# Input layouts prepared on the host, a deeper first-stage pipeline and a second gate buffer in a graph-LSTM kernel

### What is the reference?

```python
# x: (64, 128, 128) as (batch B, time T, feature D); adj: (128, 128)
h = relu(einsum('ts,bsh->bth', adj, x @ Wg0 + bg0))
h = relu(einsum('ts,bsh->bth', adj, h @ Wg1 + bg1))
for p in 1, 2, 3, 4:                       # windows of p steps along t
    wins = h[:, :nw*p, :].reshape(B*nw, p, H)
    last = lstm_last(Wih[p-1], Whh[p-1], bih[p-1], bhh[p-1], wins)
    h[:, p-1::p, :] = last                 # the last step of each window is overwritten
x = layernorm(x + h)
# second part: A_hat = normalised(adj + I), two linear layers with batch norm
hid = relu(batchnorm(A_hat @ x @ W1.T + b1))
o = batchnorm(hid @ W2.T + b2)
out = layernorm(x + o)
```

### Which lines change?

The host now passes x and takes out with time first, the weights transposed, adj together with its transpose, and all small vectors as one array of columns. The kernel loads these directly and no longer turns them. x has three slots, and its first chunk is issued first, from ScalarE's queue; the LSTM weights are loaded and split by GpSimd as the chunks go on. AGG1 has two banks and two buffers and runs two iterations ahead of H1, so that CELL moves from 5 to 6. The gates of p = 1 have two sets of buffers. The inverse square root of the degrees is computed by GpSimd. The first LSTM inputs are issued in two portions, before the last two CELLs. The diff, cut to its core:

```diff
+X_SLOTS = 3
...
-        xs = [gnn1.tile(f"xs{k}", [128, NB, D]) for k in range(SLOTS)]
-        agg1 = gnn1.tile("agg1", [128, COLS])
+        xs = [gnn1.tile(f"xs{k}", [128, NB, D]) for k in range(X_SLOTS)]
+        agg1 = [gnn1.tile(f"agg1{k}", [128, COLS]) for k in range(SLOTS)]
...
-        p1_gate = {g: gnn1.tile(f"p1_gate{g}", [128, COLS]) for g in P1_GATES}
+        p1_gate = [{g: space.tile(f"p1_gate{k}{g}", [128, COLS]) for g in P1_GATES} for k, space in enumerate((gnn1, gnn1_more))]
...
-        AGG1, H1, Z2, H2, CELL = 0, 1, 2, 3, 5
+        AGG1, H1, Z2, H2, CELL = 0, 2, 3, 4, 6
-        h2_bank, z2_bank, h1_bank, agg1_bank, spare = bank[NG:NG + 5]
-        WEIGHTS_AT = {2: 0, 4: 1, 5: 2, 6: 3, 7: 4, 8: 5, 9: 6}
+        h2_bank, z2_bank, h1_bank = bank[NG:NG + 3]
+        agg1_bank = bank[NG + 3:NG + 3 + SLOTS]
...
         def sp_gnn1(sp):
-            sp.dma_start(adj_sb[:, :], adj).then_inc(adj_in, 16)
-            load_x(0)
-            sp.dma_start(bg1_row[:, :], bg1.rearrange("(o d) -> o d", o=1)).then_inc(wg_in, 16)
-            sp.dma_start(wg0[:, :], Wg0).then_inc(wg_in, 16)
-            sp.dma_start(wg1[:, :], Wg1).then_inc(wg_in, 16)
-            load_x(1)
-            load_lstm_weights(sp, 0)
-            for c in range(SLOTS, CHUNKS):
-                sp.wait_ge(agg1_made, c - SLOTS + 1)
-                load_x(c)
+            sp.dma_start(adjT[:, :], adj[1]).then_inc(adjT_in, 16)
+            sp.dma_start(wg0[:, :], Wg0).then_inc(wg0_in, 16)
+            for c in range(1, X_SLOTS):
+                load_x(sp, c)
+            sp.dma_start(bg1_all[:, 0, :], bg1.rearrange("(o d) -> o d", o=1).to_broadcast([128, D])).then_inc(bg1_in, 16)
+            for c in range(X_SLOTS, CHUNKS):
+                sp.wait_ge(agg1_made, c - X_SLOTS + 1)
+                load_x(sp, c)
...
         def pool_gnn1(pool):
-            for n in range(VECTORS_BY_ACT, len(VECTORS)):
-                load_vector(pool, n, rows_by_pool)
-            pool.dma_start(w1_nat[:, :, :], W1.rearrange("(n h) d -> h n d", n=HALVES)).then_inc(small_in, 16)
-            pool.dma_start(w2_nat[:, :, :], W2.rearrange("o (n h) -> o n h", n=HALVES)).then_inc(small_in, 16)
-            for n in range(1, len(GROUPS)):
-                load_lstm_weights(pool, n)
+            pool.wait_ge(agg1_made, 1)
+            load_lstm_weights(pool, 0)
+            pool.wait_ge(half_made, 1)
+            pool.wait_ge(dve_prep, 6)
+            nc.gpsimd.tensor_tensor(degs[:, 5:6], degs[:, 4:5], minus_half[:, 0:1], ALU.pow).then_inc(degs_root_out, 1)
+            for n, (p, k) in enumerate(GROUPS):
+                pool.wait_ge(agg1_made, 4 + n)
+                if n + 1 < len(GROUPS):
+                    load_lstm_weights(pool, n + 1)
+                else:
+                    pool.dma_start(w1T[:, :, :], W1.rearrange("d (n h) -> d n h", n=HALVES)).then_inc(small_in, 16)
+                    pool.dma_start(w2T[:, :, :], W2.rearrange("(n h) o -> h n o", n=HALVES)).then_inc(small_in, 16)
+                pool.wait_ge(w_in[n], 16)
+                nc.gpsimd.tensor_copy(w_hi[p][k][:, :, :], w_nat[n][:, :, :]).then_inc(prep_hi, 1)
+                pool.wait_ge(prep_hi, n + 1)
+                nc.gpsimd.tensor_tensor(w_lo[p][k][:, :, :], w_nat[n][:, :, :], w_hi[p][k][:, :, :].bitcast(F32),
+                                        ALU.subtract).then_inc(prep_lo, 1)
...
         def pe_gnn1
-            pe_busy_small(4)
-            pe.wait_ge(adj_in, 16)
-            pe.wait_ge(ident_made, 1)
-            nc.tensor.transpose(bank[0][:, 0:T], adj_sb[:, :], ident[:, :])
-            pe.wait_ge(dve_prep, 1)
-            nc.tensor.transpose(bank[0][:, 256:384], a_norm[:, :], ident[:, :]).then_inc(prep_made, 1)
-            pe_busy_small(2)
-            pe.wait_ge(act_prep, 1)
+            pe_busy_small(8)
+            pe.wait_ge(adjT_in, 16)
+            nc.tensor.matmul(bank[1][:, 0:T], ones[:, :], adjT[:, :], start=True, stop=True).then_inc(row_sums_made, 1)
...
                 c = at_chunk(j, CELL)
-                    need(pe, p1_gates_out, c * NG)
                     pe.wait_ge(h2_lo_out, c + 1)
-                    for g in P1_GATES:
+                    if c == 0:
+                        pe.wait_ge(prep_lo, 1)
+                    for n, g in enumerate(P1_GATES):
                         ps = gate_bank[g][:, :]
+                        if c > 0:
+                            pe.wait_ge(p1_gates_out, (c - 1) * NG + n + 1)
...
                 early(j)
-                if j in WEIGHTS_AT:
-                    weight_group(WEIGHTS_AT[j])
...
-                if j == CHUNKS + CELL - 1:
-                    before_last_cell()
+                before_cell(j - CELL)
                 iteration(j)
...
         def act_gnn1(act):
-            for n in range(VECTORS_BY_ACT):
-                load_vector(act, n, rows_by_act)
+            load_x(act, 0)
+            act.dma_start(adj_sb[:, :], adj[0]).then_inc(adj_in, 16)
+            act.dma_start(cols[:, :], vectors).then_inc(cols_in, 16)
+            act.dma_start(wg1[:, :], Wg1).then_inc(wg1_in, 16)
...
-                    need(act, p1_state_made, lstm)
+                    need(act, p1_state_made, lstm + 1 - SLOTS)
...
-        def pe_first_inputs(pe):
-            pe_inputs(pe, 0, 0, 0)
+        def pe_first_inputs(pe, c):
+            if c == CHUNKS - 2:
+                pe_inputs(pe, 0, 0, 0, slice(0, 2))
+            if c == CHUNKS - 1:
+                pe_inputs(pe, 0, 0, 0, slice(2, 3))
```

More of the change, by code:

```diff
@@ L107, with build @@
 KB = 1024
-def build(nc, x, adj, Wg0, bg0, Wg1, bg1, Wih, Whh, bih, bhh, W1, b1, g1, be1, W2, b2, g2, be2, out):
-    x_v = x.rearrange("b t d -> t b d")
-    out_v = out.rearrange("b t d -> t b d")
+def build(nc, x, adj, Wg0, Wg1, bg1, vectors, Wih, Whh, W1, W2, out):
+    x_v = x
+    out_v = out
     with ExitStack() as kept:
@@ L120, in build @@
         gnn_start = SB_END - GNN - LSTM_A - LSTM_B
-        whole = Space(nc, SB_START, gnn_start - SB_START)
+        whole = Space(nc, SB_START, gnn_start - 8 * KB - SB_START)
         gnn1 = Space(nc, gnn_start, GNN)
         gnn2 = Space(nc, gnn_start, GNN)
+        hh_start = gnn_start - 8 * KB
+        gnn1_more = Space(nc, hh_start, 8 * KB)
+        hh_space = Space(nc, hh_start, 8 * KB)
         work_a = Space(nc, gnn_start + GNN, LSTM_A)
@@ L156, in build @@
         NG = len(P1_GATES)
-        p1_gate = {g: gnn1.tile(f"p1_gate{g}", [128, COLS]) for g in P1_GATES}
-        p1_cell, p1_cell_tanh, p1_state = (gnn1.tile(n, [128, COLS]) for n in ("p1_cell", "p1_cell_tanh", "p1_state"))
+        p1_gate = [{g: space.tile(f"p1_gate{k}{g}", [128, COLS]) for g in P1_GATES} for k, space in enumerate((gnn1, gnn1_more))]
+        p1_cell, p1_cell_tanh = (gnn1.tile(n, [128, COLS]) for n in ("p1_cell", "p1_cell_tanh"))
+        p1_state = gnn1_more.tile("p1_state", [128, COLS])
         w_hi, w_lo = [[] for _ in range(SKIPS)], [[] for _ in range(SKIPS)]
@@ L182, in build @@
         xr = [whole.tile(f"xr{k}", [128, NB, D]) for k in range(SLOTS)]
-        hh = [whole.tile(f"hh{k}", [128, HALVES, COLS]) for k in range(SLOTS)]
+        hh = [hh_space.tile(f"hh{k}", [128, HALVES, COLS]) for k in range(SLOTS)]
         agg2 = [hh[k][:, 0, :] for k in range(SLOTS)]
@@ L195, in build @@
         broot, brs, scale, mshift, shift = (whole.tile(n, [128, 3, 1]) for n in ("broot", "brs", "scale", "mshift", "shift"))
-        adj_in, wg_in, small_in = sem("adj_in"), sem("wg_in"), sem("small_in")
-        rows_by_act, rows_by_pool = sem("rows_by_act"), sem("rows_by_pool")
+        adj_in, wg0_in, wg1_in, small_in = sem("adj_in"), sem("wg0_in"), sem("wg1_in"), sem("small_in")
+        adjT_in, bg1_in, cols_in = sem("adjT_in"), sem("bg1_in"), sem("cols_in")
         w_in = [sem(f"w_in{n}") for n in range(len(GROUPS))]
         ident_zero, ident_made, ones_made = sem("ident_zero"), sem("ident_made"), sem("ones_made")
[L201 to L204, removed]
+        prep_hi, prep_lo = sem("prep_hi"), sem("prep_lo")
+        dve_prep = sem("dve_prep")
+        row_sums_made, bias_made, degs_root_out, half_turned = (
+            sem(n) for n in ("row_sums_made", "bias_made", "degs_root_out", "half_turned"))
+        x_in = [sem(f"x_in{k}") for k in range(X_SLOTS)]
         agg1_made, agg1_out = sem("agg1_made"), sem("agg1_out")
@@ L252, in build @@
[L252 to L256, removed]
-        def sp_gnn1(sp):
-            def load_x(c):
-                sp.dma_start(xs[c % SLOTS][:, :, :], x_v[:, c * NB:(c + 1) * NB, :]).then_inc(x_in[c % SLOTS], 16)
-            sp.dma_start(adj_sb[:, :], adj).then_inc(adj_in, 16)
-            load_x(0)
-            sp.dma_start(bg1_row[:, :], bg1.rearrange("(o d) -> o d", o=1)).then_inc(wg_in, 16)
-            sp.dma_start(wg0[:, :], Wg0).then_inc(wg_in, 16)
-            sp.dma_start(wg1[:, :], Wg1).then_inc(wg_in, 16)
-            load_x(1)
-            load_lstm_weights(sp, 0)
-            for c in range(SLOTS, CHUNKS):
```

(152 more changed lines are left out.)

28 lines of the change are left out of this document (4 added, 24 removed).

### Where does the old version spend its time?

One profiled execution on the slowest core, in us unless ns is written; L12 is line 12 of the kernel. 1 busy time (PEld: TensorE's weight loads), 2 busy tenths in 40 slices (PEclk: granted clock), 3 DMA queues, 4 the chain that ended last, 5 costly groups with the idle time before them and its releaser, 6 DMA issues.

```text
span 442.0 us, 6070 instructions
## 1 busy us (share of the span) xinstructions
PE 421.0 (95%) x2038; PEld 326.6 (74%) x2038; DVE 350.4 (79%) x784; ACT 309.0 (70%) x573; POOL 76.2 (17%) x156
## 2 busy tenths in 40 slices
PE   7899999998999999999999999999979999999992
PEld 6788888876778888999998888777856665444772
DVE  3359988899797797878787666899969997688886
ACT  3476677776686668576766555755689996884586
POOL 8000000000000000000000000224657750000662
PEclk8999999999999999999999999999999999999998
DMA  7410111200000000000000000001102310000255
GB/s 221 132 47 28 46 49 49 71 1 0 0 2 1 0 1 0 1 0 1 1 0 2 0 0 1 1 24 35 38 26 75 94 48 0 0 1 0 64 153 167
DMA packets 27144, 15.28 MB, mean 35 GB/s; under 512 B 1155, under 2 KB 26666, under 8 KB 27114
## 3 DMA queue, kind: packets, MB, share of 16 engines
q1 hardware_dynamic: 26306, 13.05, 10.2%
q0 software_dynamic: 736, 1.84, 1.3%
q10 hardware_dynamic: 72, 0.02, 0.0%
HBM read 10.70 MB, written 4.19 MB: 34 GB/s over the span
## 4 chain that ended last, share of the span: by engine, by line
PE 70%; ACT 13%; DVE 12%; issue 2%; DMA 1%; POOL 1%; DVEq 0%; ACTq 0%; POOLq 0%
PE bank L573 8%; PE bank L575 8%; PE bank L574 8%; PE bank L906 6%; PE bank L585 5%; PE bank L587 5%; PE bank L586 5%; ACT hid L963 4%; ACT x L791 3%; PE bank L368 3%; PE bank L363 3%; PE bank L357 3%; PE bank L374 3%; PE bank L920 3%; PE bank L910 2%
## 5 line engine op out<-in xcount | busy, mean ns | idle before, releaser
L626 ACT ACTIVATE gate<-bank,gate_bias 128x512 f32<-128x512 f32 (+1 forms) x182 | 114.5, 668 | 50.5 <-PE bank L587 50.5
L573 PE MATMUL bank<-H_hi,w_hi 128*128 128x512 f32 (+1 forms) x182 | 71.0, 390 | 2.9 <-ACT p_gate L415 1.3
L575 PE MATMUL bank<-H_hi,w_lo 128*128 128x512 f32 (+1 forms) x182 | 70.6, 388 | 0.0
L574 PE MATMUL bank<-H_lo,w_hi 128*128 128x512 f32 (+1 forms) x182 | 70.5, 388 | 0.0
L833 POOL TENSOR_TENSOR h_sum<-H_hi,H_lo 128x512 f32<-128x512 f32 x16 | 21.5, 1350 | 281.0 <-DVE H_lo L688 273.7
L656 DVE TENSOR_TENSOR cell_in<-gate,gate 128x512 f32<-128x512 f32 (+1 forms) x32 | 21.5, 671 | 35.9 <-ACT gate L626 35.9
L585 PE MATMUL bank<-state_hi,w_hi 128*128 128x512 f32 (+1 forms) x128 | 49.0, 383 | 0.3 <-DVE state_lo L688 0.3
L587 PE MATMUL bank<-state_hi,w_lo 128*128 128x512 f32 (+1 forms) x128 | 48.8, 381 | 0.0
L586 PE MATMUL bank<-state_lo,w_hi 128*128 128x512 f32 (+1 forms) x128 | 48.7, 381 | 0.0
L632 ACT ACTIVATE cell_tanh<-cell 128x512 f32<-128x512 f32 (+1 forms) x50 | 30.5, 610 | 19.9 <-DVE cell L666 18.1
L573 PEld LDWEIGHTS bank<-H_hi,w_hi 128*128 128x128 f32 x182 | 34.2, 188 | 10.7 <-ACT p_gate L415 1.7
(11 more groups left out here) (137 smaller groups left out, 853.4 us busy)
## 6 DMA issues: line engine op xcount, KB each, us to landing
xs<-in_x_dram SPq DMA_DIRECT2D x16, 256.0 KB, 2.8
xr<-in_x_dram SPq DMA_DIRECT2D x16, 256.0 KB, 2.8
out_dram<-normed SPq DMA_DIRECT2D x16, 256.0 KB, 2.3
w_nat<-in_L_gnn_Wih_dram POOLq DMA_DIRECT2D x3, 256.0 KB, 4.7
w_nat<-in_L_gnn_Whh_dram POOLq DMA_DIRECT2D x3, 256.0 KB, 4.8
w_nat<-in_L_gnn_Wih_dram SPq DMA_DIRECT2D x1, 256.0 KB, 3.9
w_nat<-in_L_gnn_W_dram POOLq DMA_DIRECT2D x2, 128.0 KB, 3.1
wg<-in_L_gnn_Wg_dram SPq DMA_DIRECT2D x2, 64.0 KB
```

The source lines that it names most:

```text
L573: nc.tensor.matmul(ps, w_hi[p - 1][0][:, g, :], in_hi, start=True, stop=False)
L574: nc.tensor.matmul(ps, w_hi[p - 1][0][:, g, :], in_lo, start=False, stop=False)
L575: last = nc.tensor.matmul(ps, w_lo[p - 1][0][:, g, :], in_hi, start=False, stop=step == 0)
L626: nc.scalar.activation(gate[x][g][:, 0:n], gate_bank_of(x, g)[:, 0:n], FUNCS[g], bias=gate_bias[:, j:j + 1]).then_inc(gates_out[x], 1)
```

### How long did it take before?

| quantity | value |
|---|---|
| time, median of 3 runs | 443.07 us (442.27 to 443.78) |
| the profiled execution | 443.91 us, span 442.0 us |
| PE busy | 421.0 us (95%) |
| DVE busy | 350.4 us (79%) |
| ACT busy | 309.0 us (70%) |
| POOL busy | 76.2 us (17%) |
| chain that ended last | PE 70%, ACT 13%, DVE 12%, issue 2%, DMA 1%, POOL 1% |

### Faster or slower?

Run time went down by 1.2%.

The changed kernel takes 437.81 us (median of 4 runs, 437.17 to 438.17) where the kernel before takes 442.67 us in the same series; the ratio is 0.9884, with a 95% interval of 0.9869 to 0.99. That is 4.9 us faster. The forecast was 433.8 us with a range of 430.5 to 437.5: right in its direction, and about twice as large as what came.

The account below looks back on a forecast made before the run. The prediction took TensorE to bound the kernel where the change acts, after an opening in which it starves. Transposes 2.2 us plus opening 7.5 us less contention 0.4 us gave 9.3 us, so 433.8 us, range 430.5 to 437.5.

Parts of the forecast that it names:

- TensorE bounds the middle of the stage: First cell matmul at 24.81 us to about 93 us: the chain of waits lies on TensorE without a gap.
- a transpose removed is worth its length (2.2 us): After 24.81 us: five weight groups lose their 0.44 us transposes on TensorE, 2.2 us saved.
- the opening gives 7.5 us: Before the first cell: start at 18.2 us, comparing with 17.3 after credit for one aggregation, against 24.8; 7.5 us saved.
- The start of the first aggregation: Opening: estimated at 3.5 us instead of 4.58 us, since adjT and x arrive ready to use.
- The 13.2 us of products: Opening, ahead of the first cell: 11 products of 0.89 us and 4 weight products of 0.86 us on TensorE.
- 1.5 us of losses: Opening: 1.5 us added to the products for latency and the lower clock.
- The sum: Whole kernel: 2.2 + 7.5 - 0.4 = 9.3 us saved, so 433.8 us.
- 0.89 us because one more aggregation is done: Opening: one more aggregation already behind the first cell, so 18.2 us compares with 17.3.
- contention with GpSimd costs about 0.4 us: Weight splits on GpSimd beside VectorE's work: contention may cost about 0.4 us.
- the tail only shifts: End of the first stage: VectorE's tail, which ended at 114.56 us, shifts with TensorE.
- the second gate set does not shorten it: Tail: VectorE still waits 0.77 us for the tanh in each cell, which the second gate buffer does not shorten.
- The way to the other side: Late weights hold the first cell to about 27 us, VectorE paces at 6 us per chunk: 445 us; slower given 0.03.

### Why was the prediction right in direction and too large?

**What the measured gain is made of.** Most of it comes from the opening of the first stage, the next part from the weights. In the traces, the first gate matmul is 3.47 us earlier (24.81 to 21.34 us). Five weight transposes of 0.44 us that TensorE no longer does give 2.2 us, and GpSimd's split of the weights takes 0.95 us of that back. The part of the weights is shown by a run: with only the weights' layout changed in the kernel before, the time fell from 443.05 to 440.75 us; the first gate matmul was 0.6 us earlier there. The rest of the opening is seen in the traces alone, and no run separated the small vectors, the square root and adj; the trace of before shows 1.45 us of waiting for the vectors there, and then two products at a granted clock of 0.50, 1.71 and 1.65 us instead of 0.86 and 0.89 us. The last state of the first stage is 5.30 us earlier, and the whole traces differ by 6.4 us, 1.5 us more than the medians. The traced execution of before was 1.2 us above its median. Which stage holds that excess stays open, as only one execution of before was traced.

**That TensorE bounds the middle of the stage, and that a transpose removed is worth its length (2.2 us): right.** The period fell from 6.08 to 5.63 us, in the changed kernel and with the weights' layout alone.

**That the opening gives 7.5 us, with the first gate matmul at 18.2 us: this is the step that failed. The opening gave 3.47 us, and the first gate matmul came at 21.34 us.** It was wrong in three places.

1. The start of the first aggregation was put at 3.5 us, when adjT and x land; it is at 4.92 us. The diff doubled the warming matmuls from four to eight, and they run to 4.77 us, 16 passes of 0.24 us each (a matmul takes two). With four of them the aggregations started at 4.13 us, but the 16 passes took 2.73 us instead of 2.06, and the next product started at 6.73 us against 6.82 us. So in that execution the earlier start was not kept. Whether it is lost each time is not shown: with eight warming matmuls and the same opening the 16 passes took from 1.95 to 2.75 us, and the first gate matmul came between 21.12 and 22.18 us.
2. The 13.2 us of products ahead of the first gate matmul were given 1.5 us of losses, a figure worked out from no row; they had 3.2 us (4.92 to 21.34 us is 16.4 us). TensorE waits 0.62 us for h, 0.49 us for z, and 1.12 us for h_lo of the first chunk, and the products around those waits are longer (1.13 to 1.16 us instead of 0.89). The last wait comes from VectorE's order: h_lo stands behind pre and z of later chunks in the same iteration, and pre waits for a product that TensorE issues late in the iteration before. The same wait of 1.2 us was in the kernel before.
3. The sum credited 0.89 us because one more aggregation is done when the first gate matmul starts. About 0.5 us of it arrived. From the first gate matmul of chunk 10 to the last p_state it takes 28.09 us in the changed kernel, and 28.63 us with the pipeline one iteration shorter; in this tail VectorE sets the pace, with cells 3.9 us apart. The timed runs do not resolve it: the shorter pipeline took 437.91 us, the changed kernel 437.81 us.

**That contention with GpSimd costs about 0.4 us: right in kind, too small.** It cost 0.95 us on TensorE. VectorE's p_state took 1.78 instead of 0.69 us and H_hi 1.58 instead of 0.72 us while GpSimd cast or subtracted; with fills that read nothing in GpSimd's place, they kept 0.69 and 0.74 us, and the first eight gate groups started in exact 5.63 us steps. The Trainium skill, "SBUF — State Buffer", section "SBUF: two separate sides", says that GpSimd and VectorE share one pair of ports as an exclusive lock, which a VectorE operation with two SBUF inputs needs against a GpSimd operation that reads SBUF. The trace agrees: p_state (two SBUF inputs) waits for the whole subtraction, h_lo (one from PSUM) takes its usual 0.69 us beside a cast. H_hi, a cast with one SBUF input, was held too. This was no reason for most of the shortfall: the stretched operations add up to 3.7 us on VectorE, and TensorE lost a quarter of that.

The three places and the contention make 1.4 + 1.7 + 0.35 + 0.55 = 4.0 us, and 9.3 - 4.0 = 5.3 us is what the traces show at the last p_state. Behind it the traces gain 1.04 us that the sum had at nothing: 0.35 us up to the first matmul on a new LSTM state, 0.38 us in the LSTMs and 0.31 us behind the last matmul. The 0.31 us are in all six kernels with the change (7.75 to 7.77 us from the end of the last matmul to the end, 8.06 and 8.08 us in the two kernels that pass out in its old layout), though no run changed that layout alone; the causes of the other two stay open. The medians show 1.5 us less than the traces, so it is in part luck that their 4.9 us lies near 5.3.

**That the tail only shifts, and that the second gate set does not shorten it: right for VectorE's cells, incomplete for TensorE.** The cells of the tail stay 3.9 us apart with one set or two. But with one set of gate buffers TensorE stands still for 2.70 us instead of 1.87 us before the LSTM's next matmuls. In the profiled execution the granted clock then stood at 0.50, the lower of its two levels, for some 6 us; the longer wait and the clock cost 3.1 us together. The median was 439.1 us, and two executions at a mean clock of 0.995 took 438.1 and 438.48 us, so the second set can spare a loss that the prediction did not look for, but not in every execution.

**The way to the other side, that the weights loaded and split on GpSimd arrive late:** it did not come. The first split of GpSimd ended at 15.2 us, 6 us before it was needed.

### What carries over to other kernels?

An opening is not as short as its data are early: walk through it wait by wait with the program order of each engine, and count TensorE's first products at the length that its first matmuls show. Work done ahead on one engine is not worth its full length when another engine ends the stage: here VectorE ended it, and about 0.5 of 0.89 us arrived. When work is moved to GpSimd, check which VectorE operations will run beside it, those with both inputs in SBUF and casts above all; here, spread over slack, the stretch cost a quarter of its length. One trace of each kernel is not enough to place a gain of a few microseconds: openings with the same TensorE instructions differed by 1.06 us from one execution to another.

### What did the runs show of the hardware?

- TensorE's 16 warming passes take 3.79 us, 0.24 us each, and later passes 0.11 us, while the granted clock of that stretch reads 1.00 in the profile. With half of the warming matmuls left out, the aggregations that start at 4.13 us still run slowly (16 passes in 2.73 us). With all of them, 16 passes from about 4.9 us on took 1.95, 2.06 or 2.75 us in three executions. The Trainium skill, "TensorE: Matmul & The Clock Gate", section "Part 1: The HAM clock gate", says that the throttled state is the default and that activity releases it; the lengths of the matmuls agree, the clock column of this stretch does not show it.
- The granted clock fell to half in the tail of some executions and not of others with nearly the same idle time. With four warming matmuls TensorE was busy 0.60 and 1.55 us in the stretches 102 to 104 and 104 to 106 us and the clock read 0.68, 0.50 and 0.96 from 104 us on; the changed kernel had 0.59 and 1.55 us in the same stretches, and 1.00. From the last p_state to the first matmul on a new state it took 7.22 us with four warming matmuls and 6.38 us in the changed kernel, a loss of 0.8 us; with one set of gate buffers, a longer wait and the lower clock took 3.1 us. That is as much as the effects under test.
